# The combined logarithm and exponential table named in the last loop step and in the closing part of a state-space and feed-forward kernel

### What does this kernel compute?

```python
def attn(x):                       # x normalised over the features
    u = silu(conv3(x))             # along the sequence, per feature
    B, C = split(u @ W_bc + b_bc)  # 16 states each
    dt = softplus((u @ W_dt + b_dt) @ W_dtp + b_dtp)
    h[t] = exp(-exp(A_log) * dt[t]) * h[t-1] + B[t] * x[t] * dt[t]
    return sum_n(C[t] * h[t]) + x * Dcoeff

def ffn(x):
    h = gelu(layer_norm(x) @ ternary_quant(w1).T + b1)
    return layer_norm(h) @ ternary_quant(w2).T + b2

x = x + attn(layernorm(x))
x = x + ffn(layernorm(x))
```

### What was edited?

Two calls that load the combined table (`natural_log_exp_and_others`) are put in, ahead of the first decays of step 15 and ahead of the first decays of chunk LAST.

```diff
@@ -521,6 +521,8 @@
             for s in range(1, n_chunks - 1):
                 if live(s - 2):
                     copy_sums(s - 2)
+                if s == 15:
+                    act.preload_act_table_set(EXP_LN)
                 decays(s, 0)
                 if live(s - 2):
                     mean_square(s - 2)
```

### What does the profiler show before the change?

How to read it: one execution, slowest core, us unless ns; L and a number is a source line. 1 busy time by engine, 2 the same in 40 slices (tenths; PEclk the granted TensorE clock), 3 DMA queues, 4 the chain that set the end, 5 groups by cost and what they waited for, 6 DMA issues and landing times.

```text
span 531.2 us, 6050 instructions
## 1 busy us (share of the span) xinstructions
PE 484.4 (91%) x1728; PEld 181.2 (34%) x1728; DVE 477.4 (90%) x231; ACT 480.6 (90%) x713; POOL 416.6 (78%) x191
## 2 busy tenths in 40 slices
PE   7977688999999999999999999999999998686895
PEld 5522333233333333332333333333323332221333
DVE  4699999999999999999999999999999999957910
ACT  6789799999999999999999999999999997996974
POOL 2358688897979799898979797998989796756741
PEclk9989899999999999999999999999999998989998
DMA  3387808365382818274554729182736546140000
GB/s 116 78 213 181 218 15 194 85 136 150 76 222 49 217 41 219 71 174 124 133 163 95 203 56 230 26 197 79 181 98 138 139 108 170 32 126 1 31 20 31
DMA packets 30528, 64.21 MB, mean 121 GB/s; under 512 B 6296, under 2 KB 8096, under 8 KB 30496
## 3 DMA queue, kind: packets, MB, share of 16 engines
q1 hardware_dynamic: 30496, 63.82, 47.9%
HBM read 9.27 MB, written 4.19 MB: 25 GB/s over the span
## 4 chain that ended last, share of the span: by engine, by line
POOL 51%; issue 40%; DVE 3%; SPq 2%; PE 1%; DMA 1%; POOLq 1%; ACT 0%; DVEq 0%; ACTq 0%
POOL state L318 36%; POOL ob L337 4%; POOL x2r L324 3%; POOL drive_in L305 3%; POOL drive_in L310 3%; DVE state L694 2%; SPq L196 2%; DVE driven L683 1%; POOL ob L331 1%; POOL xr L299 1%; PE side L790 1%; DMA xf<-xT 1%; PE driven L757 0%; DMA outT<-ob 0%; POOLq L58 0%
## 5 line engine op out<-in xcount | busy, mean ns | idle before, releaser
L318 POOL TENSOR_TENSOR state<-state,C_rep 128x2048 f32<-128x2048 f32 (+1 forms) x68 | 291.1, 4281 | 64.5 <-DVE state L694 64.4
L694 DVE TENSOR_TENSOR_SCAN state<-decay,driven 128x2048 f32<-128x2048 f32 (+1 forms) x68 | 283.4, 4167 | 5.1 <-ACT decay L399 3.1
L399 ACT ACTIVATE decay<-rep,neg_a 128x510 f32<-128x510 f32 (+1 forms) x272 | 165.9, 685 | 0.0
L683 DVE SCALAR_TENSOR_TENSOR driven<-side,consts,rep 128x2048 f32<-128x2048 f32 (+1 forms) x68 | 151.7, 2231 | 10.8 <-PE side L822 5.5
L822 PE MATMUL side<-u,consts 128*128 128x512 f32 (+1 forms) x136 | 71.1, 605 | 7.7 <-ACT rstd_f L419 4.5
L855 PE MATMUL side<-x2r,w1c 128*128 128x512 f32 (+1 forms) x136 | 63.3, 606 | 9.8 <-POOL x2r L324 5.5
L837 PE MATMUL y_ps<-state,gather 128*32 128x512 f32 (+1 forms) x544 | 68.4, 579 | 2.8 <-POOL state L318 2.7
L884 PE MATMUL side<-hid,w2c 128*128 128x512 f32 (+1 forms) x136 | 58.8, 577 | 0.0
L466 ACT ACTIVATE hid<-side,bias 128x512 f32<-128x512 f32 (+1 forms) x68 | 44.8, 662 | 13.9 <-PE side L855 12.2
L804 PE MATMUL side<-xr,conv_d 128*128 128x512 f32 (+1 forms) x102 | 45.3, 579 | 1.9 <-POOL xr L299 1.7
L855 PEld LDWEIGHTS side<-x2r,w1c 128*128 128x128 f32 x136 | 25.3, 198 | 48.8 <-issue 28.9
(11 more groups left out here) (126 smaller groups left out, 616.1 us busy)
## 6 DMA issues: line engine op xcount, KB each, us to landing
rep<-drive_in SPq DMA_DIRECT2D x240, 128.0 KB, 2.4
C_rep<-c_sb SPq DMA_DIRECT2D x60, 256.0 KB, 4.8
xf<-xT SPq DMA_DIRECT2D x15, 256.0 KB, 3.8
xb<-xT SPq DMA_DIRECT2D x15, 256.0 KB, 4.0
outT<-ob SPq DMA_DIRECT2D x15, 256.0 KB, 2.8
rep<-drive_in SPq DMA_DIRECT2D x32, 64.0 KB, 2.0
C_rep<-c_sb SPq DMA_DIRECT2D x8, 128.0 KB, 2.7
consts<-cols SPq DMA_DIRECT2D x1, 512.0 KB, 4.6
```

The source lines that it names most:

```text
L318: g.tensor_tensor(h, h, wide(C_rep[:, c % 2, i], c).unsqueeze(1).broadcast_to([P, JS, width(c)]), ALU.mult).then_inc(s_gate, 1)
L399: last = a.activation(starts(groups(decay[:, n % DECAYS], c)[:, j]), starts(wide(rep[:, c % 2, j], c)), ACT.Exp, scale=neg_a[:, JS * i + j ...
L683: v.scalar_tensor_tensor(groups(driven, c), wide(side[SPREAD_BANK[i]], c).unsqueeze(1).broadcast_to([P, JS, width(c)]), col("bB")[:, i:i + ...
L694: v.tensor_tensor_scan(state[:, n % STATES, 0:size], decay[:, n % DECAYS, 0:size], driven[:, 0:size], 0.0, ALU.mult, ALU.add).then_inc(s_s ...
```

### How long did it take before?

| | |
|---|---|
| time, median of 3 | 533.92 us (532.95 to 534.88) |
| the profiled execution | 533.0 us, span 531.2 us |
| busy: TensorE / VectorE / ScalarE / GpSimd | 91% / 90% / 90% / 78% |
| mean granted clock of TensorE | 0.983 |
| table loads at lines that name a table in the loop: L539, L543, L546 | 15, 14, 13 |
| table loads at activations: L399, L438, L487, L489, L455, L458 | 3, 1, 2, 2, 2, 2, all behind 447 us |

### Did it help?

Run time went down by 0.95%.

| | before | after |
|---|---|---|
| time, median of 6 | 533.98 us | 528.57 us (527.75 to 529.79) |
| the profiled execution | 533.0 us, span 531.2 us | 527.8 us, span 525.9 us |
| ratio after / before | | 0.9905, 95% interval 0.9877 to 0.9933 |

The kernel is faster by 5.4 us, 0.95%. First the head of the profile page of the kernel after.

The account below looks back on a forecast made before the run. The prediction took ScalarE until rstd_b to bound step 15, then VectorE itself. Its terms, 6.0 us plus 0.5 us in the closing part, gave 6.5 us, from 533.9 to 527.4 us, between 525.4 and 529.6 us.

Parts of the forecast that it names:

- Ten loads go, none comes back: Step 15 and closing part: two named loads replace the first of each stretch; ten of 1.283 us go, 12.8 us of ScalarE.
- What is saved is VectorE's idle time, not ScalarE's time: Step 15: rstd_b about 7 us earlier; VectorE regains 1.81 us before t and most of 4.34 us before driven.
- The wait ahead of the scan of LAST stays at 2.52 us: VectorE's wait for the decay ahead of the LAST scan stays 2.52 us, since one load remains in that path.
- The closing part gives about 0.5 us: Closing part: four more loads go, but last scan and gate regain only about 0.4 us, VectorE's spread wait, perhaps 0.6 us.

### Why was the prediction right in its range and wrong in two of its terms?

**The main cause.** The kernel became faster because seven table loads of 1.283 us on ScalarE, all ahead of rstd_b in step 15, became one. (rstd_b is the factor of the feed-forward part's normalisation; GpSimd's x2r needs it, TensorE's first products need x2r, and behind them in step 15 stands the spread, the product that the last `driven` of VectorE needs.) Of the 5.4 us, 4.22 us lie in one stretch of VectorE, from the first scan of chunk 15 to the sum x of chunk 16 (LAST, the last one): 55.37 us before, 51.15 us after, and 51.16 us with the named load in step 15 alone. So the gain of that stretch comes with the load in step 15, and the four loads saved in the closing part added nothing measurable to it.

**Ten loads go, none comes back: right.** ScalarE's instructions fell from 713 to 703, and exponentials and logarithms follow each other without a load behind the named one. The Trainium skill, "ScalarE: Activation LUTs", section "Table sets: the hidden batching unit", says that one set has both functions, so that a logarithm and then an exponential need one load. The trace agrees: the logarithm of rstd_b starts at 462.47 us and its exponential at 463.17 us, with no load between.

The same page of the Trainium skill, section "What ACT_TABLE_LOAD costs", gives about 1283 ns for the load and about 1380 ns for a drain beside it. The load's time agrees (1283 ns in every group). The traces show no such drain: three loads in a row took 3.86 us, and they began 0.02 us behind the end of the activation ahead of them. By the page's figures ten loads would be 26.6 us, an estimate; measured, ScalarE's busy time fell by 12.9 us, and the measurement decides.

**What is saved is VectorE's idle time, not ScalarE's time: right, with one link of the path misplaced.** The prediction counted VectorE's waits of 1.81 us (ahead of t, the scaled output of the feed-forward part) and 4.34 us (ahead of the last `driven`). Both are gone, 6.15 us; rstd_b came 7.2 us earlier against the first scan of chunk 15, where about 7 us were forecast. But only the 4.34 us hung on rstd_b. The 1.81 us hung on the square sq_b, which ScalarE computes earlier: TensorE stood idle for 1.55 us for it ahead of the feed-forward part's second product, which t needs, and only five of the seven loads stand before it. Two loads added between sq_b and rstd_b brought back a wait for the spread of 0.69 us and none ahead of t. And of the 4.34 us not all was loads: before, the first products ran at a granted clock of 0.68 and took 5.40 us instead of 4.03 us; where all seven loads were in place and the clock was 1.00, the wait was 3.23 us. That this part went too is luck: the prediction had no low clock in it.

That place decides was shown both ways: three loads (3.86 us) where ScalarE was idle cost nothing (50.77 us for the stretch), and two loads (2.57 us) ahead of rstd_b made it 51.73 us.

**The wait ahead of the scan of LAST stays at 2.52 us: wrong.** It was 4.17 us. The forecast had one load in that path and took all else in it for unchanged. But TensorE's granted clock was 0.56 in 475 to 478 us, behind 3.62 us in which it was idle, and TensorE's sums over the hidden layer, on which this scan's decay hangs, took 3.27 us instead of 1.92 us. With four products that nobody reads put into that gap the clock was 1.00, the sums took 1.92 us and the wait was 2.52 us again. That the clock hangs on what the array did before is also what the Trainium skill says in "TensorE: Matmul & The Clock Gate", Part 1; the filled gap agrees. That the gap had grown from 2.45 to 3.62 us is not shown to be the reason: behind a gap of 2.45 us ahead of the same sums the clock stayed at 1.00 before the change, but was 0.65 with the closing load alone and 0.57 with two loads added ahead of rstd_b. What keeps it up behind the one and not the others stays open.

**The closing part gives about 0.5 us: wrong in the kernel after.** VectorE's wait for the spread there, 0.40 us before, was 0.96 us after. In the closing part the spread stands behind the second product, and so behind sq_b and the products ahead of it; a second time of low clock (0.70 in 487 to 492 us) held these up. With the named load of the closing part alone, the clock was up there, and the 0.40 us and a gap of 0.18 us were gone, as forecast. With both loads and the gap filled they were gone too.

**The sum.** 6.5 us were forecast from these terms. With the gap filled the stretch took 48.65 us, 6.72 us less than before; as an estimate, some 1.1 us of that is the low clock that before had in its first products (a wait of 4.34 instead of 3.23 us), which leaves 5.6 us for the loads at full clock. In the kernel after, the low clock took back 2.50 us and 4.22 us were left. From 533.98 us that alone would have given 529.8 us, just outside the stated range of 525.4 to 529.6 us. That the median moved by 5.4 us and the time came within 1.2 us of the forecast is therefore in part luck. Behind the stretch the profiled execution of after gained 1.75 us: its granted clock was 1.00 in the last products, where before had 0.64. This is not shown to be the change's doing. With the named load in step 15 alone, so with the closing part as before, that part took 22.0 us as after, and with one load added 48 us ahead of them the last second products of the feed-forward part again took 2.89 us instead of 1.89 us. With the closing load alone the time fell by 0.28% (interval 0.09 to 0.46%), while the stretch moved by 0.07 us. What share of executions of each kernel has the low clock at which place was not measured, and so the last 1.2 us stay open.

### What carries over to other kernels?

Where a kernel names its activation tables by hand in a loop, look at the steps where that naming stops: in this kernel each turn between exponential and logarithm then cost a load of 1.283 us, to be seen as table loads under activation lines. Price them by the idle time that ends with that engine on the engine which sets the pace (6.15 us here), not by their sum (12.8 us), and fix first the stretch where this idle time is. Then look at the gaps on TensorE ahead of products that lie on the path, and at the granted clock behind them: here a low clock behind such a gap took back 2.5 of 6.7 us, and a few products that nobody reads won it back. Before the change a low clock had lengthened one of the waits too, so a wait read from one trace is not all the doing of the engine it is put down to.

### What did the runs show that had not been expected?

Adding 3.17 us of products to TensorE, in its idle time ahead of the hidden sums of step 15, shortened the kernel: 526.79 us, a ratio to before of 0.9863 against 0.9905 without them, and a stretch of 48.65 against 51.15 us. And of three named loads of the same table in a row the trace shows one load, while of silu's, the combined and silu's table it shows three, 3.86 us.
